# Mamba stage: the D-skip moved from TensorE matmuls to a ScalarE scale and a GpSimd add, 64-column injections merged to 128 columns, and the work slots shifted

## The chip, the cores and the metric

The kernel runs on one core of a Trainium2 chip. The metric is the device time of one execution in microseconds (us), as the median of several runs.

## The reference, cut to what matters

Four Mamba layers, an FFN with FP4-rounded operands, an attention block and the FFN again run over `x[8, 256, 128]`. The change touches only the Mamba layers, whose reference is:

```python
xz = einsum('bld,ed->ble', x, in_w); xi, z = split(xz, 2)
xc = silu(causal_depthwise_conv(xi, cw) + cb)              # "u" in the kernel
dt, Bm, Cm = split(einsum('bld,ed->ble', xc, xp_w), [8, 24])
delta = softplus(einsum('blr,dr->bld', dt, dtw) + dtb)
A = -exp(A_log)
# step t:  h = exp(delta_t * A) * h + (delta_t * u_t) * B_t ;  y_t = sum_s h[s] * C_t[s]
y = selective_scan(...) + u * D                            # the skip
y = y * silu(z)
out = einsum('bld,od->blo', y, ow)
```

There are 256 inner channels, 16 states and 8 sequences of 256 steps, all in FP32.

## The kernel before, in words

The Mamba stage works on pairs of sequences. Four layers times four pairs give 16 pair-rounds n. Each round has 16 sub-steps k (global number K = 16n + k): four groups g of four states, two halves h of the channels, two sequences e. The order of the work is written out by hand for each engine as a loop over n and k, and semaphores tie the engines together. One sub-step is:

- **inject** (TensorE, L498): `inject(K + 2)` is issued in step K and waits until scan K is done (two PSUM buffers `inj`). It expands delta·u·B into PSUM with 64x64 tiles of the array: two column groups q, two row groups j, two column halves m, so 8 matmuls. Each FP32 matmul is two records in the trace, so there are 16 records of 256 columns, four at a time.
- **decays** (ScalarE, L682): `decays(K + 3)`, four exponentials; it waits for scan K - 1.
- **scans** (VectorE, L778): four scans, which read `inj` and `decay` and write `hid` (three buffers, so scan K waits for product K - 3).
- **products** (GpSimd, L845): `hid` times the spread rows of C, into `prod`.
- **add_states** (TensorE, L521): in steps k of 0, 1 modulo 4, products of the group before are summed into the PSUM tensor `y` by identity matmuls of 64x64 tiles, 512 columns (16 records a step).

Between these, the next pairs are prepared in fixed slots: `xp` (k=2), `dt` (k=3), `bt` (k=5), `out` of the pair before (k=6), `z` (k=7), `dut` (transposes of delta·u, k=10), `xi` (k=11), `conv` (k=14 and 15, 64x64 tiles) on TensorE; their PSUM banks form a ring of two (class `Ring`), so a matmul waits until ScalarE has read the bank before the last. ScalarE reads them in slots of its own: `silu_u` and `silu_gate` with two table loads (k=1), `read_xp` (k=3, ahead of the decays of that step), `read_dt` (k=4), `softplus` (k=6), `read_bt` (k=7), `read_out` (k=8), `read_z` (k=9), `read_dut` (k=11), `read_xi` (k=12). VectorE does `gating` (y times gate) after scan 3, `clamp` (L766, a min into `soft`) after scan 5 and the end of the softplus (L770) after scan 7. GpSimd computes du = delta·u (`times_u`, L294) after product 7 and, once a layer, `layer_weights` after product 11 (L831, L833).

The skip u·D is done on TensorE (`skip`, L510): four matmuls with diagonal matrices `diag_d`, which open the accumulation in `y` at k=4. GpSimd makes `diag_d` once a layer.

Excerpts of the hand-written order on TensorE and ScalarE:

```python
inject(K + 2)
if part < 2 and K >= 4:
    if k == 4 and part == 0:
        skip(n)
    add_states(G - 1, part)
...
if k == 3 and n + 1 < NPAIR:
    read_xp(n + 1)
decays(K + 3)
if k == 1:
    silu_u(n + 1); silu_gate(n); nc.scalar.preload_act_table_set(EXP_LOG)
```

Of the kernel before, what the change touches and what calls it, by code (L numbers as in the profile page):

```python
# [13 lines left out]
P = 128  # L14
# [11 lines left out]
INNER = 2 * DIM  # L26
# [181 lines left out]
def mamba_stage(core, x, w_xi, w_z, w_xp, w_dt, w_out, chan, ident_in, c_rows, diag_rows):  # L208
# [3 lines left out]
    with ExitStack() as stage:  # L212
# [12 lines left out]
        diag_d = sb("diag_d", [P, 2, HALVES, HALF])  # L225
# [6 lines left out]
        delta = sb("delta", [P, 2, HALVES, PT])  # L232
        soft = sb("soft", [P, HALVES, PT])
# [15 lines left out]
        s_taps, s_diag, s_aexp, s_aneg = sem("tap_diagonals"), sem("skip_diagonal"), sem("a_exp"), sem("a_neg")  # L249
# [8 lines left out]
        s_inj, s_dec, s_scan = sem("injected"), sem("decayed"), sem("scanned")  # L258
        s_prod, s_sum, s_skip, s_gated = sem("c_times_h"), sem("states_summed"), sem("skip_added"), sem("gated")
# [37 lines left out]
        with nc.Block(no_gpsimd_drain=True) as block:  # L297
# [87 lines left out]
            def _(t):  # L385
# [97 lines left out]
                def inject(K):  # L483
                    if K >= NSUB:
                        return
                    n, (g, h, e) = K // SUBS, sub(K % SUBS)
                    need(t, s_scan, K - 1)
                    if K % SUBS == 0:
                        ring.wait_read(t, "dut1", n)
                    if K % 4 == 0:  # L490
                        t.wait_ge(s_bd[K // 4 % 2], (K // 8 + 1) * 16)
                    for q in range(2):
                        for j in range(2):
                            rows = slice(j * HALF, (j + 1) * HALF)
                            at = j * BANK + q * HALF * SG
                            for m in range(2):
                                chans = q * INNER + h * P + m * HALF
                                last = nc.tensor.matmul(inj[m * HALF:(m + 1) * HALF, K % 2, at:at + HALF * SG],  # L498
                                                        du_t[rows, n % 2, e, chans:chans + HALF], b_diag[rows, K // 4 % 2, e * 2 + q, :],
                                                        start=True, stop=True)  # L500
                    last.then_inc(s_inj, 1)

                def skip(n):
                    need(t, s_gated, n)
                    t.wait_ge(s_diag, lay(n) + 1)
                    ring.wait_read(t, "conv1", n)
                    for i in range(2):
                        rows = slice(i * HALF, (i + 1) * HALF)
                        for h in range(HALVES):
                            last = nc.tensor.matmul(y[h * HALF:(h + 1) * HALF, i * BANK:(i + 1) * BANK], diag_d[rows, lay(n) % 2, h, :],  # L510
                                                    u[rows, n % 2, h, :], start=True, stop=False, skip_group_check=True)
                    last.then_inc(s_skip, 1)

                def add_states(G, part):
                    if part == 0:
                        t.wait_ge(s_prod, 4 * G + 4)
                    for s in (2 * part, 2 * part + 1):
                        for i in range(2):
                            rows = slice(i * HALF, (i + 1) * HALF)
                            for h in range(HALVES):  # L520
                                last = nc.tensor.matmul(y[h * HALF:(h + 1) * HALF, i * BANK:(i + 1) * BANK], ident[rows, rows],  # L521
                                                        prod[rows, G % 2, h, s, :], start=False, stop=(G % 4 == 3 and s == SG - 1),
                                                        skip_group_check=True)
                    if part:
                        last.then_inc(s_sum, 1)
# [21 lines left out]
                for n in range(NPAIR):  # L547
                    for k in range(SUBS):
                        K = n * SUBS + k
                        inject(K + 2)  # L550
                        G, part = K // 4, k % 4
                        if part < 2 and K >= 4:
                            if k == 4 and part == 0:
                                skip(n)
                            add_states(G - 1, part)
                        if n + 1 < NPAIR:
                            if k == 2:
                                xp(n + 1)
# [21 lines left out]
            def _(a):  # L580
# [27 lines left out]
                def silu_u(n):  # L608
                    for h in range(HALVES):
                        kind = f"conv{h}"  # L610
                        if h == 0:
                            need(a, s_skip, n - 1)
# [93 lines left out]
                read_xi(1)  # L706
                for K in range(3):
                    decays(K)
                for n in range(NPAIR):
                    for k in range(SUBS):  # L710
                        K = n * SUBS + k
                        if k == 3 and n + 1 < NPAIR:
                            read_xp(n + 1)
                        decays(K + 3)
                        if k == 1:
# [4 lines left out]
                        if n + 1 < NPAIR:  # L720
                            if k == 4:
                                read_dt(n + 1)
                            if k == 6:
                                softplus(n + 1)
                            if k == 7:
                                read_bt(n + 1)
                            if k == 9:
                                read_z(n + 1)
                            if k == 11:
                                read_dut(n + 1)  # L730
                        if k == 8 and n and not last_layer(n - 1):
                            read_out(n - 1)
                        if k == 12 and n + 2 < NPAIR:
# [90 lines left out]
            def _(p):  # L824
                def layer_weights(la):
# [6 lines left out]
                    for h in range(HALVES):  # L832
                        last = nc.gpsimd.tensor_scalar(diag_d[:, b, h, :], ident_pair[:, :], ch[:, b, h, DSKIP:DSKIP + 1], None, ALU.mult)  # L833
                    last.then_inc(s_diag, 1)
# [1021 lines left out]
```

## Time and profile before

| | |
|---|---|
| median of 3 runs | 1143.46 us (1141.92 to 1144.36) |
| profiled execution, own time | 1143.46 us |
| span of the profile | 1141.7 us, mean granted TensorE clock 0.927 |
| busy: TensorE, VectorE | 970.5 us (85%), 948.4 us (83%) |
| busy: ScalarE, GpSimd | 769.8 us (67%), 774.8 us (68%) |
| Mamba stage, in the trace | up to the last add into `resid` at 770 us |

The shares are averages over stages with different limits; the Mamba stage takes the first two thirds of the span and repeats one round 16 times, so it is read round by round. A row of the time line gives start, duration, engine, line, operation, tiles and shapes, count of merged instructions, and in brackets the idle time just before it with what ended it. For TensorE the start of one block to the start of the next is the time it really takes up; the durations of the blocks overlap, because the array is pipelined.

### The profile page before, as it was taken

The page shows a single profiled execution, that of the slowest core. Times are in us where ns is not written, and L with a number is a line of the kernel's source. Part 1 is how long each engine was busy: PE and PEld are TensorE (multiplying, and loading weights), DVE is VectorE, ACT ScalarE, POOL GpSimd, SP SyncE. Part 2 cuts the span into 40 slices and gives each one's busy share as a digit, 9 for nine tenths or more (in the row PEclk, how much of TensorE's full clock was granted, in tenths as well). Part 3 has the DMA queues.
Part 4 walks back from the last instruction along what each step waited for, and adds up shares of the span by engine and source line. Part 5 has one row for each costly group of instructions (what it writes and reads, how often), then busy time and mean ns, then how long its engine had stood idle before and what let it go on. Part 6 is the DMA issues. An engine that isn't in the chain of part 4 may idle for free. (4 is left out here: it accounts for less than half of the span.)

```text
span 1141.7 us, 25505 instructions
## 1 busy us (share of the span) xinstructions
PE 970.5 (85%) x9849; PEld 514.2 (45%) x9849; DVE 948.4 (83%) x1737; ACT 769.8 (67%) x1690; POOL 774.8 (68%) x425
## 2 busy tenths in 40 slices
PE   5799999999999999999999998871774999998375
PEld 2344444444434444444444444431453666675254
DVE  3599999999999999999999999969891456664995
ACT  4888889889898888897988878813331245544332
POOL 1488988989989889889898898963341123322252
PEclk9999999999999999999999999985786599998788
DMA  6554444435443436353445443307201011000001
GB/s 241 175 181 132 150 133 149 149 105 199 128 150 131 149 115 197 121 168 125 139 140 158 123 159 115 130 1 158 31 1 19 1 20 20 13 9 2 0 1 38
DMA packets 65420, 119.17 MB, mean 104 GB/s; under 512 B 40004, under 2 KB 46980, under 8 KB 56324
## 3 DMA queue, kind: packets, MB, share of 16 engines
q1 hardware_dynamic: 65300, 117.54, 33.1%
q8 instruction: 79, 1.29, 0.5%
q14 instruction: 41, 0.34, 0.1%
HBM read 109.13 MB, written 6.29 MB: 101 GB/s over the span
## 5 line engine op out<-in xcount | busy, mean ns | idle before, releaser
L845 POOL TENSOR_TENSOR prod<-hid,c_rep 128x1024 f32<-128x1024 f32 x256 | 612.8, 2428 | 97.0 <-DVE hid L778 96.9
L778 DVE TENSOR_TENSOR_SCAN hid<-decay,acc 128x256 f32<-128x256 f32 x1024 | 609.9, 664 | 37.4 <-PE acc L498 33.9
L682 ACT ACTIVATE decay<-delta,a_neg 128x255 f32<-128x255 f32 x1024 | 428.0, 497 | 60.6 <-DVE hid L778 60.2
L498 PE MATMUL acc<-b_diag,du_t 64*64 64x256 f32 x4096 | 273.9, 383 | 35.5 <-DVE hid L778 35.5
L521 PE MATMUL ring<-prod,ident 64*64 64x512 f32 x2048 | 245.2, 594 | 4.4 <-POOL prod L845 3.8
L498 PEld LDWEIGHTS acc<-b_diag,du_t 64*64 64x64 f32 x4096 | 145.9, 133 | 199.5 <-issue 114.5
L1661 POOL TENSOR_SCALAR_AFFINE_SELECT att_probs<-att_probs 128x512 f32<-128x512 f32 x64 | 40.6, 634 | 133.2 <-ACT att_probs L1705 133.2
L521 PEld LDWEIGHTS ring<-prod,ident 64*64 64x64 f32 x2048 | 78.2, 134 | 103.2 <-issue 82.2
L1705 ACT ACTIVATE att_probs<-acc 128x384 f32<-128x384 f32 x128 | 55.8, 488 | 78.9 <-PE acc L1472 78.9
L413 PE MATMUL ring<-xpad,diag_cw 64*64 64x512 f32 x512 | 60.5, 589 | 1.0 <-ACT xpad L606 0.9
L1470 PE MATMUL acc<-att_qk 17*128 17x256 f32 x256 | 56.6, 460 | 0.5 <-ACT att_probs L1705 0.4
L902 POOL TENSOR_TENSOR ffn_h_value<-ffn_h,ffn_h_inv 128x704 f32<-128x704 f32 x16 | 23.5, 1472 | 45.4 <-DVE ffn_h_value L925 30.3
L1599 DVE TENSOR_REDUCE att_npk<-ring 128x2 f32<-128x256 f32 x64 | 27.0, 423 | 31.8 <-PE ring L1461 31.8
L916 ACT ACTIVATE ffn_h_step<-ffn_h_step,ffn_minus_step 128x704 f32<-128x704 f32 x16 | 14.1, 882 | 57.4 <-DVE ffn_h_step L910 57.4
L1462 PE MATMUL ring<-att_qk 17*128 17x256 f32 x256 | 52.4, 474 | 0.2
L766 DVE TENSOR_SCALAR soft<-delta 128x1024 f32<-128x1024 f32 x16 | 38.7, 2418 | 16.4 <-ACT delta L643 16.4
L1182 PE MATMUL acc<-wdT,ffn_hqT 128*128 128x128 f32 (+1 forms) x192 | 30.6, 318 | 23.8 <-ACT ffn_hqT L1225 16.6
L1164 PE MATMUL ring<-wgT,ffn_xqT 128*128 128x352 f32 x64 | 31.3, 578 | 15.8 <-ACT ffn_silu L1219 11.4
L1600 DVE TENSOR_REDUCE att_npk<-ring 128x2 f32<-128x512 f32 x64 | 43.7, 682 | 0.0
L1607 DVE TENSOR_TENSOR att_qk<-att_qk,acc 128x256 f32<-128x256 f32 x32 | 13.4, 419 | 34.1 <-PE acc L1495 34.1
L1182 PEld LDWEIGHTS acc<-wdT,ffn_hqT 128*128 128x128 f32 (+1 forms) x192 | 27.2, 223 | 28.0 <-ACT ffn_hqT L1225 20.3
L475 PE MATMUL ring<-yg,wo 128*128 128x512 f32 x48 | 28.7, 729 | 11.1 <-ACT b_t L636 11.1
(166 smaller groups left out, 1349.5 us busy)
## 6 DMA issues: line engine op xcount, KB each, us to landing
c_rep<-c_rows SPq DMA_DIRECT2D x64, 1024.0 KB, 4.8
b_diag<-diag_rows SPq DMA_DIRECT2D x64, 512.0 KB, 3.8
diag_rows<-prod SPq DMA_DIRECT2D x2, 2048.0 KB, 10.6
att_qk<-in_pos_q SPq DMA_DIRECT2D x4, 768.0 KB
att_qk<-att_dense SPq DMA_DIRECT2D x32, 64.0 KB
att_qk<-in_pos_k SPq DMA_DIRECT2D x4, 288.0 KB
resid<-in_x SPq DMA_DIRECT2D x4, 256.0 KB, 3.1
c_rows<-bc SPq DMA_DIRECT2D x64, 8.0 KB, 1.5
```

What stands on the lines that cost most here:

```text
L413: last = nc.tensor.matmul(ring.bank(f"conv{i}", n)[h * HALF:(h + 1) * HALF, :], diag_cw[rows, lay(n) % 2, h, k, :], xpad[rows, h, :, k:k + ...
L498: last = nc.tensor.matmul(inj[m * HALF:(m + 1) * HALF, K % 2, at:at + HALF * SG], du_t[rows, n % 2, e, chans:chans + HALF], b_diag[rows, K ...
L521: last = nc.tensor.matmul(y[h * HALF:(h + 1) * HALF, i * BANK:(i + 1) * BANK], ident[rows, rows], prod[rows, G % 2, h, s, :], start=False, ...
L682: last = nc.scalar.activation(decay[:, K % DECAYS, s, 1:], delta[:, n % 2, h, e * SEQ + 1:(e + 1) * SEQ], ACT.Exp, scale=a_neg[:, lay(n) % ...
L778: last = nc.vector.tensor_tensor_scan(hid[:, K % HIDS, s, :], decay[:, K % DECAYS, s, :], rows[:, s, :], 0.0, ALU.mult, ALU.add)
L845: nc.gpsimd.tensor_tensor(prod[:, K // 4 % 2, h, :, at], hid[:, K % HIDS, :, :], c_rep[:, g, :, at], ALU.mult).then_inc(s_prod, 1)
L1182: last = nc.tensor.matmul(down_bank[:, i * P:(i + 1) * P], hqT[0:FK[j], k % 2, j, i * P:(i + 1) * P], core.wdT[0:FK[j], j, :], start=(j == ...
L1462: return nc.tensor.matmul(out[:, P:SPAN], q[:, P:], k, start=False, stop=True, skip_group_check=True)
L1470: nc.tensor.matmul(out[:, 0:SEQ], k[:, 0:P], q, start=True, stop=True)
L1600: last = nc.vector.tensor_reduce(npk[:, g % 2, 1, at], score_bank(u)[:, :, P:SPAN], AX, ALU.max, negate=True)
L1661: nc.gpsimd.affine_select(at, at, [[0, 4], [1, P]], ALU.is_ge, zero, base=0, channel_multiplier=-1).then_inc(s_causal, 1)
L1705: banks.read(nc.scalar.activation(probs[:, g % 3, js[i], 0:SPAN], banks.bank(f"t{i}", u)[:, 0:SPAN], ACT.Exp, scale=SCALE), f"t{i}", u)
```

## The change

- `skip` on TensorE, `diag_d` and its making on GpSimd are gone. Instead ScalarE writes `u_skip = D * u` (`scale_skip`, two copies of 128x512 with a scale) in slot k=13 for the next pair (for pair 0 ahead of the loop), and GpSimd adds `u_skip` of half h into `prod` of state 0 after products 1 and 3 (`skip(n, h)`, two adds of 128x512). The first `add_states` of a pair then opens the accumulation in `y`, and waits for both adds and for `gating` of the pair before.
- `inject` no longer splits the 128 channels into two halves m: 4 matmuls (8 records) with a stationary operand of 64 rows by 128 columns instead of 8 (16 records) of 64 by 64. The moving operand keeps its 256 columns.
- Slots: TensorE `dut` from k=10 to 9, `xi` from both in k=11 to one each in k=10 and 11. ScalarE `silu_u`, `silu_gate` from k=1 to 0; `read_xp` still at k=3, now behind the decays of that step; `read_bt` from k=7 to 6, ahead of `softplus`; `read_z` 9 to 8, `read_dut` 11 to 10, `read_out` 8 to 7, `read_xi` 12 to 11. GpSimd `times_u` from after product 7 to after product 8.

```diff
                         for j in range(2):
                             rows = slice(j * HALF, (j + 1) * HALF)
                             at = j * BANK + q * HALF * SG
-                            for m in range(2):
-                                chans = q * INNER + h * P + m * HALF
-                                last = nc.tensor.matmul(inj[m * HALF:(m + 1) * HALF, K % 2, at:at + HALF * SG],
-                                                        du_t[rows, n % 2, e, chans:chans + HALF], b_diag[rows, K // 4 % 2, e * 2 + q, :],
-                                                        start=True, stop=True)
+                            last = nc.tensor.matmul(inj[:, K % 2, at:at + HALF * SG], du_t[rows, n % 2, e, q * INNER + h * P:q * INNER + (h + 1) * P],
+                                                    b_diag[rows, K // 4 % 2, e * 2 + q, :], start=True, stop=True)
-                def skip(n):
...
                 def add_states(G, part):
                     if part == 0:
                         t.wait_ge(s_prod, 4 * G + 4)
+                        if G % 4 == 0:
+                            t.wait_ge(s_skip, 2 * (G // 4 + 1))
+                            need(t, s_gated, G // 4)
...
-                            if k == 4 and part == 0:
-                                skip(n)
                             add_states(G - 1, part)
...
-                            if k == 10:
+                            if k == 9:
                                 dut(n + 1)
...
-                        if n + 2 < NPAIR and k == 11:
-                            xi(n + 2, 0)
-                            xi(n + 2, 1)
+                        if n + 2 < NPAIR and k in (10, 11):
+                            xi(n + 2, k - 10)
...
+                def scale_skip(n):
+                    ring.wait_read(a, "conv1", n)
+                    need(a, s_skip, 2 * n)
+                    for h in range(HALVES):
+                        last = nc.scalar.activation(u_skip[:, h, :], u[:, n % 2, h, :], ACT.Copy, scale=ch[:, lay(n) % 2, h, DSKIP:DSKIP + 1])
+                    last.then_inc(s_du_skip, 1)
...
-                        if k == 3 and n + 1 < NPAIR:
-                            read_xp(n + 1)
                         decays(K + 3)
-                        if k == 1:
+                        if k == 0:
                             if n + 1 < NPAIR:
                                 silu_u(n + 1)
                             silu_gate(n)
                             nc.scalar.preload_act_table_set(EXP_LOG)
                         if n + 1 < NPAIR:
+                            if k == 3:
+                                read_xp(n + 1)
                             if k == 4:
                                 read_dt(n + 1)
                             if k == 6:
+                                read_bt(n + 1)
                                 softplus(n + 1)
-                            if k == 7:
-                                read_bt(n + 1)
...
+                            if k == 13:
+                                scale_skip(n + 1)
...
+                def skip(n, h):
+
+                    p.wait_ge(s_prod, n * SUBS + 2 * h + 2)
+                    at = prod[:, n * SG % 2, h, 0, :]
+                    p.wait_ge(s_du_skip, n + 1)
+                    nc.gpsimd.tensor_tensor(at, at, u_skip[:, h, :], ALU.add).then_inc(s_skip, 1)
+
...
                         products(K)
-                        if k == 7 and n + 1 < NPAIR:
+                        if k in (1, 3):
+                            skip(n, k // 2)
+                        if k == 8 and n + 1 < NPAIR:
                             times_u(p, nc.gpsimd, n + 1)
```

## Rows read from the trace of the kernel before

**Rows 1.** Busy us in one stretch of the Mamba stage, with count, clock, DMA.

```profile
core 0: us, PE busy (x) PEld busy (x) DVE busy (x) ACT busy (x) POOL busy (x), PEclk, DMA share, GB/s
350.00:400.00 50.00, 47.51 (x526) 22.14 (x528) 47.71 (x76) 43.80 (x98) 44.84 (x20) 1.00 0.46 150
```

**Rows 2.** All gatings; then VectorE's time line, the gating of round 15.

```profile
L787 DVE TENSOR_TENSOR yg<-ring,gate x16: 1198/1199/1225, 94.4 to 766.2; 128x1024 f32<-128x1024 f32 x16
...
727.54 1.20 DVE L787 TENSOR_TENSOR yg<-ring,gate 128x1024 f32<-128x1024 f32 x1
```

**Rows 3.** Time line of TensorE in round 7.

```profile
359.38 1.90 PE L413 MATMUL ring<-xpad,diag_cw 64*64 64x512 f32 x16
361.10 1.04 PE L498 MATMUL acc<-b_diag,du_t 64*64 64x256 f32 x16
361.96 1.90 PE L521 MATMUL ring<-prod,ident 64*64 64x512 f32 x16
...
366.26 1.04 PE L498 MATMUL acc<-b_diag,du_t 64*64 64x256 f32 x16
367.23 1.08 PE L432 MATMUL ring<-u,wx 128*64 128x256 f32 x8
368.25 1.09 PE L498 MATMUL acc<-b_diag,du_t 64*64 64x256 f32 x16
369.27 1.13 PE L453 MATMUL ring<-bc,wd 8*128 8x256 f32 x8
...
378.36 1.09 PE L498 MATMUL acc<-b_diag,du_t 64*64 64x256 f32 x16 [1.18 <-DVE hid L778]
...
380.46 1.98 PE L475 MATMUL ring<-yg,wo 128*128 128x512 f32 x4 [1.01 <-ACT b_t L636]
382.38 1.09 PE L498 MATMUL acc<-b_diag,du_t 64*64 64x256 f32 x16
```

**Rows 4.** Time line of ScalarE in round 7.

```profile
361.38 1.28 ACT L615 ACT_TABLE_LOAD   x1 [0.17 <-PE ring L413]
...
364.90 1.28 ACT L719 ACT_TABLE_LOAD   x1
366.20 1.71 ACT L682 ACTIVATE decay<-delta,a_neg 128x255 f32<-128x255 f32 x4
368.42 0.38 ACT L627 ACTIVATE bc<-ring 128x256 f32<-128x256 f32 x1 [0.52 <-PE ring L432]
368.70 3.28 ACT L682 ACTIVATE decay<-delta,a_neg 128x255 f32<-128x255 f32 x8
371.89 1.54 ACT L643 ACTIVATE delta<-ring,ch 128x256 f32<-128x256 f32 x4
...
380.24 0.25 ACT L636 ACTIVATE b_t<-ring 128x32 f32<-128x32 f32 x2
```

**Rows 5.** Time line of VectorE in round 7.

```profile
373.45 2.52 DVE L766 TENSOR_SCALAR soft<-delta 128x1024 f32<-128x1024 f32 x1 [0.49 <-ACT delta L643]
375.90 4.72 DVE L778 TENSOR_TENSOR_SCAN hid<-decay,acc 128x256 f32<-128x256 f32 x8
```

**Rows 6.** Time line of GpSimd in round 7, then of round 9.

```profile
370.73 4.70 POOL L845 TENSOR_TENSOR prod<-hid,c_rep 128x1024 f32<-128x1024 f32 x2 [1.07 <-DVE hid L778]
378.38 5.65 POOL L845 TENSOR_TENSOR prod<-hid,c_rep 128x1024 f32<-128x1024 f32 x2 [2.96 <-DVE hid L778]
...
384.00 2.51 POOL L294 TENSOR_TENSOR du<-delta,u 128x512 f32<-128x512 f32 x2
386.46 18.66 POOL L845 TENSOR_TENSOR prod<-hid,c_rep 128x1024 f32<-128x1024 f32 x8
...
485.23 1.08 POOL L831 TENSOR_TENSOR diag_cw<-ident_pair,ch 128x512 f32<-128x512 f32 x1
```

**Rows 7.** Groups by line and shape up to 870 us: busy us, mean ns, idle before.

```profile
L498 PE MATMUL acc<-b_diag,du_t 64*64 64x256 f32 x4096 | 273.9, 383 | 35.5 <-DVE hid L778 35.5
...
L615 ACT ACTIVATE u<-ring,ch 128x512 f32<-128x512 f32 x32 | 20.2, 683 | 0.2
...
L510 PE MATMUL ring<-u,diag_d 64*64 64x512 f32 x128 | 16.6, 589 | 0.0
```

More of the change, by code:

```diff
@@ L224, in mamba_stage @@
         wd = sb("wd", [P, 2, INNER])
-        diag_d = sb("diag_d", [P, 2, HALVES, HALF])
         wo = sb("wo", [P, 2, HALVES, DIM])
@@ L232, in mamba_stage @@
         delta = sb("delta", [P, 2, HALVES, PT])
+        u_skip = sb("u_skip", [P, HALVES, PT])
         soft = sb("soft", [P, HALVES, PT])
@@ L248, in mamba_stage @@
         s_w, s_wxi, s_chan = sem("weights_loaded"), sem("in_proj_loaded"), sem("channels_loaded")
-        s_taps, s_diag, s_aexp, s_aneg = sem("tap_diagonals"), sem("skip_diagonal"), sem("a_exp"), sem("a_neg")
+        s_taps, s_aexp, s_aneg = sem("tap_diagonals"), sem("a_exp"), sem("a_neg")
         s_stats, s_mom, s_log0, s_rstd, s_norm = (sem(f"mamba_{n}") for n in ("stats", "moments", "logvar", "rstd", "normed"))
@@ L258, in mamba_stage @@
         s_inj, s_dec, s_scan = sem("injected"), sem("decayed"), sem("scanned")
+        s_du_skip = sem("skip_scaled")
         s_prod, s_sum, s_skip, s_gated = sem("c_times_h"), sem("states_summed"), sem("skip_added"), sem("gated")
@@ L495, in inject @@
                             at = j * BANK + q * HALF * SG
-                            for m in range(2):
-                                chans = q * INNER + h * P + m * HALF
-                                last = nc.tensor.matmul(inj[m * HALF:(m + 1) * HALF, K % 2, at:at + HALF * SG],
-                                                        du_t[rows, n % 2, e, chans:chans + HALF], b_diag[rows, K // 4 % 2, e * 2 + q, :],
-                                                        start=True, stop=True)
-                    last.then_inc(s_inj, 1)
-                def skip(n):
[L504 to L512, printed above, removed]
+                            last = nc.tensor.matmul(inj[:, K % 2, at:at + HALF * SG], du_t[rows, n % 2, e, q * INNER + h * P:q * INNER + (h + 1) * P],
+                                                    b_diag[rows, K // 4 % 2, e * 2 + q, :], start=True, stop=True)
+                    last.then_inc(s_inj, 1)
                 def add_states(G, part):
@@ L521, in add_states @@
                                 last = nc.tensor.matmul(y[h * HALF:(h + 1) * HALF, i * BANK:(i + 1) * BANK], ident[rows, rows],
-                                                        prod[rows, G % 2, h, s, :], start=False, stop=(G % 4 == 3 and s == SG - 1),
+                                                        prod[rows, G % 2, h, s, :], start=(G % 4 == 0 and s == 0), stop=(G % 4 == 3 and s == SG - 1),
                                                         skip_group_check=True)
@@ L611, in silu_u @@
                         if h == 0:
-                            need(a, s_skip, n - 1)
+                            need(a, s_du_skip, n - 1)
                             need(a, s_du, n - 1)
@@ L706, in _ @@
                 read_xi(1)
+                scale_skip(0)
                 for K in range(3):
@@ L723, in _ @@
                             if k == 6:
+                                read_bt(n + 1)
                                 softplus(n + 1)
-                            if k == 7:
-                                read_bt(n + 1)
-                            if k == 9:
+                            if k == 8:
                                 read_z(n + 1)
-                            if k == 11:
+                            if k == 10:
                                 read_dut(n + 1)
-                        if k == 8 and n and not last_layer(n - 1):
+                            if k == 13:
+                                scale_skip(n + 1)
+                        if k == 7 and n and not last_layer(n - 1):
                             read_out(n - 1)
-                        if k == 12 and n + 2 < NPAIR:
+                        if k == 11 and n + 2 < NPAIR:
                             read_xi(n + 2)
@@ L831, in layer_weights @@
                     nc.gpsimd.tensor_tensor(diag_cw[:, b], one, taps, ALU.mult).then_inc(s_taps, 1)
-                    for h in range(HALVES):
-                        last = nc.gpsimd.tensor_scalar(diag_d[:, b, h, :], ident_pair[:, :], ch[:, b, h, DSKIP:DSKIP + 1], None, ALU.mult)
-                    last.then_inc(s_diag, 1)
                 def products(K):
```

## The prediction

> **What bounds the kernel now.** I first read the busy time of one 50 us stretch of the Mamba stage: TensorE 47.5, VectorE 47.7, ScalarE 43.8, GpSimd 44.8 [rows 1]. All four engines are near full, so no share names the bound, and the round has to be walked. The gatings come once a round: from 94.4 to 727.54 lie 14 rounds, 45.2 us each [rows 2]. A quiet round is 44.74 us (I read it from round 7 to round 8, whose rows repeat; a layer's weights on GpSimd and a drop of the clock lengthen others).
>
> In the time lines of round 7 I follow what ends each wait. I start where TensorE and GpSimd both waited for VectorE: the end of scan 6. The scans 6 and 7 begin at 375.90 and take 4.72 together, so scan 6 ends at 378.31, and injection 8 starts at 378.36 [rows 3, 5]. Call this moment T6. The round then has three links.
>
> - **Link A, TensorE, T6 to the end of `conv`.** `out` starts at 380.46 after 1.01 us of waiting for ScalarE's `b_t` [rows 3]; from there TensorE is back to back. Where a summing or `conv` block stands beside the injection it needs 1.72 + 0.86 = 2.58 us a step (359.38, 361.10, 361.96 [rows 3]) against about 2.34 for four scans (half of 4.72 less the overlap [rows 5]), so VectorE waits. `conv` ends at 359.38 + 1.90 = 361.28, in the next round 406.02: link A is 27.7 us.
> - **Link B, ScalarE, from there to the end of `read_dt`.** The table load starts at 361.38, 0.17 after that wait; then two silus and a second table load to 366.18, decays, `read_xp`, eight decays, `read_dt` to 373.43 [rows 4]: 12.15 us, of which 0.52 are a wait for `xp`.
> - **Link C, VectorE.** The clamp starts at 373.45 and takes 2.52, though GpSimd's products end at 370.73 + 4.70 = 375.43, and the clamp 0.54 after them [rows 5, 6]. So it stood behind GpSimd's product. Scan 6 follows.
>
> **The change, part by part.**
>
> *`skip` off TensorE.* 128 records of 512 columns in 16 rounds [rows 7], 8 a round, four at a time, are two waves of 0.43 (a quarter of 1.72), 0.86 us a round. They stood at k=4, between `dt` and T6, where TensorE still idles 1.18 before injection 8 [rows 3]. Gain on the path: nothing. What comes in its place on TensorE is a wait for the second add, behind which injection 7 stands; scan 7 is due after the clamp, so about 2 us of it is covered.
>
> *The two copies on ScalarE at k=13.* The nearest row is the silu of the same size, 0.68 each [rows 7], 1.3 us a round. ScalarE is idle 6.2 of 50 us [rows 1], and at k=13 its decays are those of a scan three steps ahead, so they may come 1.3 late. Cost nothing; 1.3 a round without that cover. The one ahead of the loop lies beside `conv` of pair 1.
>
> *The two adds on GpSimd.* 128x512 with two inputs costs half of 2.51 [rows 6], plus a wait on its own product: 1.4 each, 2.8 a round. GpSimd idles 2.96 before product 6 and 1.07 before product 4 [rows 6]: the adds fit, but nothing is left. From T6: products 6 and 7 take 5.65, product 8 2.33, `times_u` 2.46, thirteen products of 2.33 (18.66/8) 30.3, adds 2.8 [rows 6], small waits 0.6: product 5 of the next round ends 44.1 after T6. A clamp that starts before this ends at 44.1 + 0.54, scan 6 at 44.6 + 2.4 = 47.0. Only if the clamp comes before product 5 starts (41.8) can it go 2.3 earlier.
>
> By the Trainium skill, SBUF — State Buffer, Who interferes with whom, VectorE in a two-port mode and GpSimd exclude each other for a whole instruction; the clamp's 0.54 behind the product [rows 5, 6] agrees.
>
> *Injection with 128 columns.* The stream is the same: 16 records four at a time or 8 records two at a time are four waves of 0.215. `dt`, with 128 columns in two row groups, has 8 records in 1.13 against 1.04 to 1.09 for the injection [rows 3], so I take the two tiles to overlap. What is new is a change of tile shape against the 64x64 blocks beside it. In the rows each change of shape costs: injection to `xp` is 0.97 instead of 0.86 (gap 0.11); `xp` to injection 1.02, so 0.11 again and 0.05 for the first wave, whose weights aren't there yet (1.09 instead of 1.04); before a 128-column block that first wave is 0.09 (1.13) [rows 3]. A 128-column injection between 64x64 blocks is then 0.11 + 0.09 + 0.11 + 0.05 = 0.35 longer. All changes seen here alter the rows of the tile; 64x64 to 64x128 alters only the columns, and no row shows that. Bounds: 0 and 0.35. I take 0.35, as `xp`, which alters only the rows, pays like those that alter both.
>
> By the Trainium skill, TensorEngine Tiling (Array Packing), Key Properties, a change of tiling mode drains the array, a change of tile doesn't, and 64x64 and 64x128 are two modes. That is the case with 0.35; without the rule it would be the case with 0.
>
> *Link A after.* `read_bt` ahead of `softplus` lets `out` start 1.07 after T6 instead of 2.10: minus 1.03. Steps 6 and 7 (already beside other shapes) plus 0.1; step 8 plus 0.3; steps 9 to 11 plus 0.7 (0.35 once, `xi` split into two blocks, so one more change each way 0.2, first waves 0.15); step 12 plus 0.3; 13 to 15 plus 1.05. Sum plus 1.4, `conv` ends 29.1 after T6. `times_u` ends 10.9 after T6, `dut` would come at 11.9: hidden, by 1 us.
>
> *Link B after.* With `silu_u` at k=0 the decays of step 1 no longer fill the wait for `conv` (it can't be earlier than scan 15 allows); they and those of steps 2 and 3 (5.0 together) stand behind it, and `read_xp` behind them. Table and silus 4.9 after the wait, 5.0, 0.4, decays 1.7, `read_dt` 1.5 [rows 4] give 13.5 instead of 12.15, plus 1.3. `dt` on TensorE is then 2.5 late, and the `c_store` on SP with it, and the next group of diagonals behind that; both are due steps later. `xp` is done before it is read.
>
> *Sum of a round.* `read_dt` ends 29.1 + 13.5 = 42.6 after T6, after 41.8, so the clamp meets product 5: the round is 47.0, against 45.2 on average. Fourteen rounds: 1.8 x 14 = 25. In three of them `diag_cw` (1.04 [rows 6]) moves product 5: plus 3. Round 0 (the adds before its clamp) 1, round 15 (eight summing steps with 0.35, half under VectorE) 1.5, rounds 13 and 14, where `z` waits for the add into `resid` and the chain starts later, 2.5 (my estimates from the same terms). Together 33: 1143.46, the profiled execution's own time and also the median, becomes **1176 us**.
>
> **The rivals.**
>
> - *The column change costs nothing* (other side). Place: the ten steps with a 64x64 block. Link A is then 27.1 (the split of `xi` stays), `read_dt` ends at 40.6, before 41.8: the clamp slips in ahead of product 5 and T6 comes at 44.5. Rounds save 0.7 of 45.2, in all 9.8, less 2.4 for the weights and 4 in the rounds at the ends: about 1140. It decides below about 0.25 a step. For it: the row groups stay as they are; against it: `xp`.
> - *A part of the price*, or ScalarE alone late: `read_dt` near 41.8, rounds fall on either side of product 5: 1146 to 1165.
> - *Two 64x128 tiles don't overlap.* Injection 1.72 instead of 0.86: 0.86 x 16 x 16 = 220 more than the forecast, near 1396. `dt` speaks against.
> - *GpSimd is later than summed* (adds at 1.6, the clamp in each round behind a product and product 7 behind the softplus), or the clock drops in the new wait of TensorE for `dt` (1.7 us a round by link B): 1 us a round more, 1192.
>
> **How the numbers follow.** Forecast 0.60 (its own range 1166 to 1184), no price 0.21, part 0.11, later still 0.07, no overlap 0.01. The range 1138 to 1188 leaves out half of "no price" and most of the last two. Within 0.2% (2.3 us) a measurement can't tell this kernel from an unchanged one. Faster 0.19 and same 0.02 come from "no price", same 0.04 from "part", slower 0.75 from the rest.
>
> **What would show it.** Right: `add_states` starts about 1.07 after its injection and the injection 1.81 after the block ahead; `out` follows injection 8 without a wait; decays of step 1 after the second table load; GpSimd idle before product 6 near 2.9 only because T6 is late, and the clamp 0.54 behind product 5. Wrong: steps with summing still 2.58 apart, or a clamp that runs ahead of product 5, or a new wait of TensorE for `s_skip` that moves scan 7.

## The result and the profile after

The changed kernel takes **1195.5 us** (median of 4 runs, 1194.45 to 1196.18) against 1143.88 (4 runs, 1141.92 to 1144.36): ratio 1.0454, 95% interval 1.0436 to 1.0472. It is 52 us slower, where 33 were forecast and the range ended at 1188. The profiled execution took 1195.5 itself; its span is 1193.8, its mean granted clock 0.919. The kernels further down ran in three batches, each with the kernel before beside it (medians 1147.03, 1148.88 and 1144.12); a ratio compares executions of one batch and leaves disturbed ones out, which is why one ratio below, 0.9995, isn't the quotient of its medians.

First the gatings again, of the changed kernel ([rows 2] of before).

```profile
L783 DVE TENSOR_TENSOR yg<-ring,gate x16: 1198/1198/1223, 102.9 to 817.1; 128x1024 f32<-128x1024 f32 x16
...
776.93 1.20 DVE L783 TENSOR_TENSOR yg<-ring,gate 128x1024 f32<-128x1024 f32 x1
```

They split the 52.1 us of span as follows. Forecast is what my sum had for each part.

| part | before | after | more | forecast |
|---|---|---|---|---|
| up to the first gating | 94.4 | 102.9 | 8.5 | 1 |
| 14 intervals | 45.22 each | 48.14 each | 40.9 | 30.5 |
| last pair (to the last gating) | 38.7 | 40.2 | 1.5 | 1.5 |
| behind the last gating | 375.5 | 376.7 | 1.2 | 0 |

The intervals aren't alike. I took the 13 rounds from T6 to T6 (T6 is the end of scan 6, as in the prediction) between 114.4 and 742.5, and sorted them by one thing: when the end of the softplus on VectorE was done in the round's own beginning.

| end of softplus, after T6 | rounds | length | `conv` ends after T6 |
|---|---|---|---|
| 3.5 us (on time) | 4 | 45.2 to 48.4, mean 46.8 | 29.0 in three, 30.5 in one |
| 5.8 to 6.9 us (late) | 9 | 47.5 to 50.1, mean 49.0 | 31.2 in seven, 32.2 in two |

A round of the first kind. Time line of TensorE, then ScalarE, VectorE and GpSimd of the changed kernel around T6 = 454.57 ([rows 3 to 6] of before).

```profile
447.01 1.13 PE L454 MATMUL ring<-bc,wd 8*128 8x256 f32 x8 [1.30 <-ACT bc L621]
448.07 1.13 PE L497 MATMUL acc<-b_diag,du_t 64*128 64x256 f32 x8
449.14 1.95 PE L511 MATMUL ring<-prod,ident 64*64 64x512 f32 x16
451.02 1.13 PE L497 MATMUL acc<-b_diag,du_t 64*128 64x256 f32 x8
452.08 1.95 PE L511 MATMUL ring<-prod,ident 64*64 64x512 f32 x16
453.96 0.30 PE L443 MATMUL ring<-ident,bc 16*128 16x16 f32 x4
454.63 1.14 PE L497 MATMUL acc<-b_diag,du_t 64*128 64x256 f32 x8 [0.37 <-DVE hid L774]
455.69 1.98 PE L476 MATMUL ring<-yg,wo 128*128 128x512 f32 x4
```

```profile
454.35 0.29 ACT L630 ACTIVATE b_t<-ring 128x32 f32<-128x32 f32 x2 [1.37 <-PE ring L443]
454.52 1.06 ACT L643 ACTIVATE soft<-soft 128x1024 f32<-128x1024 f32 x1
```

```profile
452.16 4.72 DVE L774 TENSOR_TENSOR_SCAN hid<-decay,acc 128x256 f32<-128x256 f32 x8
456.81 1.29 DVE L766 TENSOR_TENSOR delta<-delta,soft 128x1024 f32<-128x1024 f32 x1
...
496.70 2.41 DVE L762 TENSOR_SCALAR soft<-delta 128x1024 f32<-128x1024 f32 x1 [0.91 <-ACT delta L637]
```

```profile
454.65 5.67 POOL L838 TENSOR_TENSOR prod<-hid,c_rep 128x1024 f32<-128x1024 f32 x2 [2.96 <-DVE hid L774]
...
492.67 1.27 POOL L846 TENSOR_TENSOR prod<-prod,u_skip 128x512 f32<-128x512 f32 x1
493.90 4.67 POOL L838 TENSOR_TENSOR prod<-hid,c_rep 128x1024 f32<-128x1024 f32 x2
```

The reader is to see four things. A step with a summing block is 452.08 - 449.14 = 2.94 long. `out` follows injection 8 without a wait. The clamp ends at 499.11, which is 0.54 after product 5 (493.90 + 4.67 = 498.57). And ScalarE waited 1.37 for `bt`, so the softplus behind it reached VectorE at 456.81, about 0.2 us before product 7 could start (product 6 of 2.36 us ends at 457.01).

A round of the second kind, the same places around T6 = 405.48, and the stretch 399.7 to 403.1 by itself (start:end, length, busy us of the engines with counts, PEclk, DMA share, GB/s).

```profile
397.94 1.13 PE L454 MATMUL ring<-bc,wd 8*128 8x256 f32 x8 [1.30 <-ACT bc L621]
399.00 1.41 PE L497 MATMUL acc<-b_diag,du_t 64*128 64x256 f32 x8
400.34 3.31 PE L511 MATMUL ring<-prod,ident 64*64 64x512 f32 x16
403.58 1.13 PE L497 MATMUL acc<-b_diag,du_t 64*128 64x256 f32 x8
404.65 1.95 PE L511 MATMUL ring<-prod,ident 64*64 64x512 f32 x16
406.52 0.30 PE L443 MATMUL ring<-ident,bc 16*128 16x16 f32 x4
...
413.70 1.13 PE L497 MATMUL acc<-b_diag,du_t 64*128 64x256 f32 x8 [0.92 <-DVE hid L774]
```

```profile
399.70:403.10 3.40, 3.40 (x21) 0.83 (x18) 2.49 (x3) 3.40 (x10) 2.90 (x2) 0.50 0.52 214
```

```profile
406.91 0.28 ACT L630 ACTIVATE b_t<-ring 128x32 f32<-128x32 f32 x2 [3.00 <-PE ring L443]
407.08 1.06 ACT L643 ACTIVATE soft<-soft 128x1024 f32<-128x1024 f32 x1
```

```profile
409.35 1.96 DVE L766 TENSOR_TENSOR delta<-delta,soft 128x1024 f32<-128x1024 f32 x1 [1.57 <-ACT soft L645]
411.24 9.34 DVE L774 TENSOR_TENSOR_SCAN hid<-decay,acc 128x256 f32<-128x256 f32 x16
```

Behind the wait of 1.30 for `dt` the granted clock is 0.50 (1.2 GHz) for 3.4 us, and the summing block takes 403.58 - 400.34 = 3.24 instead of 1.88. `bt` is then 1.04 after T6 instead of 0.61 before it. `read_bt` waits for it (3.00), the softplus waits behind `read_bt`, and its end on VectorE comes 3.87 after T6 and lies behind product 7. Scan 8 starts 5.76 after T6, not 3.45. Injection 10 waits for it (0.92), `conv` ends at 31.2 instead of 29.0, and the round is 49.1.

In three rounds, those in which GpSimd makes the weights of the next layer, the clamp comes ahead of product 5. VectorE, then GpSimd, time line of the changed kernel:

```profile
156.57 0.72 DVE L762 TENSOR_SCALAR soft<-delta 128x1024 f32<-128x1024 f32 x1 [0.91 <-ACT delta L637]
```

```profile
154.38 5.15 POOL L838 TENSOR_TENSOR prod<-hid,c_rep 128x1024 f32<-128x1024 f32 x2
```

The weights push product 5 to 156.7, just behind the clamp (156.57), which then takes 0.72 instead of 2.41; the round is 45.2 instead of 46.9.

Last, the window of [rows 1] in the changed kernel, and groups of its whole span (scans, injections, the adds, the end of the softplus; busy us, mean ns, idle before, as in [rows 7]).

```profile
350.00:400.00 50.00, 48.38 (x342) 21.69 (x338) 42.40 (x70) 40.77 (x92) 44.96 (x22) 0.96 0.40 129
```

```profile
L774 DVE TENSOR_TENSOR_SCAN hid<-decay,acc 128x256 f32<-128x256 f32 x1024 | 606.7, 662 | 69.2 <-PE acc L497 67.2
...
L497 PE MATMUL acc<-b_diag,du_t 64*128 64x256 f32 x2048 | 294.3, 407 | 24.2 <-DVE hid L774 24.2
...
L846 POOL TENSOR_TENSOR prod<-prod,u_skip 128x512 f32<-128x512 f32 x32 | 40.6, 1269 | 2.5
L766 DVE TENSOR_TENSOR delta<-delta,soft 128x1024 f32<-128x1024 f32 x16 | 27.0, 1686 | 18.3 <-ACT soft L645 18.3
```

The same group of scans in the kernel before:

```profile
L778 DVE TENSOR_TENSOR_SCAN hid<-decay,acc 128x256 f32<-128x256 f32 x1024 | 609.9, 664 | 37.4 <-PE acc L498 33.9
```

The scans now wait 67.2 us for injections instead of 33.9, and VectorE is busy 42.4 of 50 instead of 47.7 [rows 1], while TensorE is busy 48.4.

### The profile page after: what moved, and what is told of

Its sections match the earlier page's. It is cut to its first block and busy times, and to the rows that moved or that the text cites. A ratio compares the mean times of both kernels' runs of the same rounds, so it can differ in the third digit from the quotient of the medians.

```text
span 1193.8 us, 21258 instructions
## 1 busy us (share of the span) xinstructions
PE 1026.2 (86%) x7673; PEld 529.2 (44%) x7673; DVE 943.2 (79%) x1737; ACT 781.3 (65%) x1722; POOL 802.9 (67%) x449
## 5 line engine op out<-in xcount | busy, mean ns | idle before, releaser
L838 POOL TENSOR_TENSOR prod<-hid,c_rep 128x1024 f32<-128x1024 f32 x256 | 605.0, 2391 | 117.1 <-DVE hid L774 117.1
L774 DVE TENSOR_TENSOR_SCAN hid<-decay,acc 128x256 f32<-128x256 f32 x1024 | 606.7, 662 | 69.2 <-PE acc L497 67.2
L676 ACT ACTIVATE decay<-delta,a_neg 128x255 f32<-128x255 f32 x1024 | 423.3, 497 | 14.3 <-DVE hid L774 14.1
L497 PE MATMUL acc<-b_diag,du_t 64*128 64x256 f32 x2048 | 294.3, 407 | 24.2 <-DVE hid L774 24.2
L497 PEld LDWEIGHTS acc<-b_diag,du_t 64*128 64x128 f32 x2048 | 179.0, 188 | 201.7 <-issue 116.6
L511 PE MATMUL ring<-prod,ident 64*64 64x512 f32 x2048 | 261.9, 629 | 4.1 <-POOL prod L838 3.4
L511 PEld LDWEIGHTS ring<-prod,ident 64*64 64x64 f32 x2048 | 68.7, 138 | 126.9 <-issue 118.7
L762 DVE TENSOR_SCALAR soft<-delta 128x1024 f32<-128x1024 f32 x16 | 30.3, 1893 | 23.7 <-ACT delta L637 23.7
L664 ACT ACTIVATE du_t<-ring 128x512 f32<-128x512 f32 x32 | 17.5, 595 | 41.6 <-PE ring L467 41.5
L1602 DVE TENSOR_REDUCE att_npk<-ring 128x2 f32<-128x512 f32 x64 | 43.6, 681 | 0.0
L846 POOL TENSOR_TENSOR prod<-prod,u_skip 128x512 f32<-128x512 f32 x32 | 40.6, 1269 | 2.5
L766 DVE TENSOR_TENSOR delta<-delta,soft 128x1024 f32<-128x1024 f32 x16 | 27.0, 1686 | 18.3 <-ACT soft L645 18.3
```

The lines of the kernel that those rows point to most:

```text
L497: last = nc.tensor.matmul(inj[:, K % 2, at:at + HALF * SG], du_t[rows, n % 2, e, q * INNER + h * P:q * INNER + (h + 1) * P], b_diag[rows, ...
L676: last = nc.scalar.activation(decay[:, K % DECAYS, s, 1:], delta[:, n % 2, h, e * SEQ + 1:(e + 1) * SEQ], ACT.Exp, scale=a_neg[:, lay(n) % ...
L774: last = nc.vector.tensor_tensor_scan(hid[:, K % HIDS, s, :], decay[:, K % DECAYS, s, :], rows[:, s, :], 0.0, ALU.mult, ALU.add)
L838: nc.gpsimd.tensor_tensor(prod[:, K // 4 % 2, h, :, at], hid[:, K % HIDS, :, :], c_rep[:, g, :, at], ALU.mult).then_inc(s_prod, 1)
L846: nc.gpsimd.tensor_tensor(at, at, u_skip[:, h, :], ALU.add).then_inc(s_skip, 1)
L1602: last = nc.vector.tensor_reduce(npk[:, g % 2, 1, at], score_bank(u)[:, :, P:SPAN], AX, ALU.max, negate=True)
```

## Experiments

Two theories stood against each other: the price of the tile shape (2.5 us of TensorE a round) makes the round, or the moved slots do (late `dt`, `bt` and softplus). The first four kernels start from the changed one.

**The injection in 64 columns again, all else changed.**

```diff
-last = nc.tensor.matmul(inj[:, K % 2, at:...], du_t[rows, n % 2, e, q * INNER + h * P:...], b_diag[...])
+for m in range(2):
+    last = nc.tensor.matmul(inj[m * HALF:(m + 1) * HALF, K % 2, at:...], du_t[rows, n % 2, e, chans:chans + HALF], b_diag[...])
```

> The changed kernel with one part undone: the injection is split again into 64 columns (16 records), all else stays. If the change of tile shape between injection and 64x64 blocks is what costs (0.35 us in each of ten steps of a round), summing steps are 2.58 to 2.65 us apart again instead of 2.94, conv ends about 27 us after scan 6 instead of 29.0, and the time falls to 1140 to 1160 us. If the slots, the GpSimd adds or the clock cost most by themselves, it stays above 1180 us.

Measured 1188.81 us (ratio 1.0347, 1.0312 to 1.0383). The price is gone (the steps are 2.58 again) and little is won: 7 us by the medians, 12 by the ratios (1.0347 for 1.0454), and in the 14 intervals nothing (48.10 each for 48.14). TensorE, then VectorE, time line of this kernel:

```profile
390.40 1.90 PE L514 MATMUL ring<-prod,ident 64*64 64x512 f32 x16
392.11 1.04 PE L499 MATMUL acc<-b_diag,du_t 64*64 64x256 f32 x16
392.98 1.90 PE L514 MATMUL ring<-prod,ident 64*64 64x512 f32 x16
```

```profile
392.47 4.72 DVE L777 TENSOR_TENSOR_SCAN hid<-decay,acc 128x256 f32<-128x256 f32 x8
397.63 3.09 DVE L769 TENSOR_TENSOR delta<-delta,soft 128x1024 f32<-128x1024 f32 x1 [0.45 <-ACT soft L648]
```

T6 is 394.87; the end of the softplus comes 2.76 after it, behind product 7, and takes 3.09 instead of 1.28. It is late in each of the 13 rounds, TensorE waits 2.27 us for `dt` in nearly all, and the clock falls to half around that wait in 11. So without the shape price the moved slots and the skip together make the kernel 3.5% slower: the first theory falls as the only cause.

**`read_bt` behind `softplus`.**

```diff
 if k == 6:
-    read_bt(n + 1)
     softplus(n + 1)
+    read_bt(n + 1)
```

> The changed kernel with read_bt behind softplus in slot k=6 instead of ahead of it. If in the rounds of 49.1 us the softplus on ScalarE stood behind TensorE's bt (read_bt waited 3.00 us, VectorE 1.57 us for the softplus), VectorE's end of the softplus comes at 2.2 us after scan 6 in every round, and about 1 us is saved in some eight rounds: near 1187 us. If that wait was covered by something else, 1195 us as before.

Measured 1190.59 (1.0382, 1.0362 to 1.0402). The end of the softplus starts at 2.23 in 10 of the 13 rounds, but the clock falls to half in 12 of them, and `out` then comes late with `bt` (2.34 after T6 instead of 1.12). The 49.1 rounds become 48.1 and the 46.9 ones go too, so the 14 intervals are 48.19 each: in the rounds nothing is won. The first gating comes at 97.1 instead of 102.9: of the 8.5 us lost ahead of it, 5.8 hang on this order.

**`read_xp` ahead of the decays of step 3 again** (so `dt` earlier), **and with it `silu_u`, `silu_gate` at k=1 again.**

```diff
+if k == 3 and n + 1 < NPAIR:
+    read_xp(n + 1)
 decays(K + 3)
...
-    if k == 3:
-        read_xp(n + 1)
```

> The changed kernel with read_xp ahead of the decays of step 3, as it was before the change. dt then comes about 1.6 us earlier. If TensorE's wait for dt is what lets the clock fall to half in six rounds, and what makes bt late, the half-clock stretches between 100 and 750 us are gone, all rounds take about 46.9 us, and the time is near 1175 us. If the drops come from elsewhere, it stays at 1190 to 1196 us.

> As a_xp_before_decays, and silu_u and silu_gate back in slot k=1. By the forecast's link B read_dt then ends about 12.2 us after conv instead of 13.1 to 13.5, 41.2 us after scan 6, just ahead of GpSimd's product 5 (41.8), so the clamp can slip in ahead of it: rounds of 44.6 to 45.5 us, 1145 to 1160 us. If the clamp still meets product 5, the rounds stay at 46.9 us and the time at 1175 us although link B is shorter.

Measured 1184.67 (1.0332, 1.0307 to 1.0357) and 1184.8 (1.0326, 1.0305 to 1.0346): the slot of the silus makes no difference. In the second of them ScalarE waits for `xp` (next row), so TensorE's `xp` holds link B up where the silus don't.

```profile
386.65 0.38 ACT L621 ACTIVATE bc<-ring 128x256 f32<-128x256 f32 x1 [1.45 <-PE ring L433]
```

With `read_xp` moved, `dt` comes 8.9 before T6 and is not waited for, and the end of the softplus is on time in 11 of the 13 rounds. The 14 intervals are 47.61 each, 7.5 us less in all. Yet four rounds are 48.55. TensorE of the first kernel in one of these:

```profile
395.47 0.30 PE L443 MATMUL ring<-ident,bc 16*128 16x16 f32 x4
397.53 1.26 PE L497 MATMUL acc<-b_diag,du_t 64*128 64x256 f32 x8 [1.76 <-DVE hid L774]
398.72 3.51 PE L476 MATMUL ring<-yg,wo 128*128 128x512 f32 x4
402.16 1.14 PE L497 MATMUL acc<-b_diag,du_t 64*128 64x256 f32 x8
```

The idle time has moved to the wait for scan 6, and the half clock (0.50 from 398.4 to 401.8) with it: `out` takes 3.44 instead of 1.92.

**One part at a time on the kernel before.** First the 128-column injection alone, then the skip alone (the two copies on ScalarE, the two adds on GpSimd, TensorE's `skip` gone), then the slots alone (the slot lines of the diff, without `scale_skip`).

> The kernel before with one part of the change alone: 128-column injections. If each injection between 64x64 blocks costs 0.35 us more (link A about 2.2 us longer, xp 0.7 more behind it, read_dt at 42.8 us after scan 6 instead of 39.9), rounds are about 47 us and the time 1170 to 1180 us, nearly the whole loss of the change. If the price of the shape is mostly covered, as splitting the injection again in the changed kernel (only 7 us back) could be read, it stays below 1155 us.

> The kernel before with the skip alone moved: ScalarE scale at k=13, two GpSimd adds, no skip matmuls, no diagonal; all slots as before. By the forecast GpSimd's added 2.8 us fit in its idle time and the clamp comes ahead of product 5: rounds of 44.5 us, 1140 to 1152 us. If the adds push the clamp or the end of the softplus behind a product in every round (VectorE's 1.3 us become 3.3), rounds are 46.5 us and more and the time is above 1165 us.

> The kernel before with all the new slots of the change alone (silu at k=0, read_xp behind the decays of step 3, read_bt ahead of softplus at k=6, dut at 9, xi over 10 and 11, times_u at 8 and so on), skip still on TensorE, injection in 64 columns. If the late dt and bt hold up the softplus (its last step reaches VectorE later than 2.39 us after scan 6, behind product 7, and ends at 5.85), rounds are 46.5 us and more and the time is 1165 to 1180 us. If the slots only hurt together with the GpSimd adds, it stays near 1145 us.

| alone | measured | ratio (interval) | rounds |
|---|---|---|---|
| injection | 1181.38 | 1.0286 (1.0251 to 1.0321) | 49.4 once, then 47.8, all alike |
| skip | 1163.94 | 1.0125 (1.0086 to 1.0163) | 44.0 early, later 46.2 to 47.7 |
| slots | 1183.75 | 1.0334 (1.0291 to 1.0376) | 46.8 to 48.8, once 49.6 |

The injection alone is a clean case. `conv` ends 30.23 after T6 instead of 27.7, `read_dt` at 43.3, the clamp behind product 5. TensorE, time line:

```profile
379.41 1.95 PE L518 MATMUL ring<-prod,ident 64*64 64x512 f32 x16
381.29 1.13 PE L496 MATMUL acc<-b_diag,du_t 64*128 64x256 f32 x8
382.36 1.95 PE L518 MATMUL ring<-prod,ident 64*64 64x512 f32 x16
```

The step is 382.36 - 379.41 = 2.95 against 2.58 [rows 3], and the round is 47.79 instead of 44.74: `conv` is 2.5 later, `read_dt` another 0.9 behind it (13.07 after `conv` instead of 12.15), and the clamp is 0.4 shorter (2.13 instead of 2.53). The slots alone make TensorE wait 2.27 for `dt`, at half clock behind it, with scan 8 at 6.55 after T6 in most rounds. The skip alone brings the clamp ahead of product 5 (1.27 us instead of 2.52), so T6 comes earlier against ScalarE's order of work, and ScalarE reads `bt` 3.19 after T6 instead of 1.92; `out` waits 2.26 for it and takes 2.67 instead of 1.9, at half clock. The parts sum to 1.0286 + 1.0125 + 1.0334 - 3 = 0.0745, and all three together cost 0.0454. They don't add. Each alone opens a wait at another place: injection alone has the clamp behind product 5 and the end of the softplus on time (2.23), the skip alone has both on time and `bt` late, the slots alone have `dt` and the end of the softplus late. How the three overlap when together was not taken apart.

**Before with `read_bt` at k=6 behind the softplus; then with `read_dt` also ahead of the decays of step 4.**

```diff
 if k == 6:
     softplus(n + 1)
-if k == 7:
     read_bt(n + 1)
```

```diff
+if k == 4 and n + 1 < NPAIR:
+    read_dt(n + 1)
 decays(K + 3)
...
-if k == 4:
-    read_dt(n + 1)
```

> The kernel before with read_bt moved from slot k=7 to k=6, behind softplus, alone. out then starts 1.0 us after scan 6 instead of 2.15, and TensorE's chain to conv is 1 us shorter. If that chain is the bound, rounds are 43.7 us and the time is 1127 to 1133 us. If GpSimd or VectorE take it back (the clamp behind product 5), 1140 us and more.

> b_bt_early with read_dt ahead of the decays of step 4 besides. The clamp is then ready when scan 5 ends, before GpSimd starts product 5 (39.0 us after scan 6). If a clamp that asks first runs in 0.7 us instead of 2.5, it is 1.8 us shorter and TensorE's bt (42.9) becomes the next limit: rounds of 43.2 us instead of 44.3, 1118 to 1126 us. If the clamp's length isn't a matter of that order, 1136 to 1140 us as b_bt_early.

Measured 1138.66 (0.9914, 0.9886 to 0.9941) and **1126.52 (0.984, 0.9812 to 0.9868): the second beats both kernels.** In the first, `out` starts at 1.08 after T6 and `conv` ends 27.3 after it, but the clamp still meets product 5 and rounds are 44.3. In the second the clamp comes before product 5. VectorE, then GpSimd, time line of the second:

```profile
405.33 0.78 DVE L765 TENSOR_SCALAR soft<-delta 128x1024 f32<-128x1024 f32 x1
406.02 4.72 DVE L777 TENSOR_TENSOR_SCAN hid<-decay,acc 128x256 f32<-128x256 f32 x8
411.37 2.89 DVE L769 TENSOR_TENSOR delta<-delta,soft 128x1024 f32<-128x1024 f32 x1 [0.63 <-ACT soft L651]
```

```profile
403.18 5.16 POOL L844 TENSOR_TENSOR prod<-hid,c_rep 128x1024 f32<-128x1024 f32 x2 [1.07 <-DVE hid L777]
408.51 4.68 POOL L844 TENSOR_TENSOR prod<-hid,c_rep 128x1024 f32<-128x1024 f32 x2 [0.17 <-DVE hid L777]
```

The clamp takes 0.78, product 5 gives way to it (two products in 5.16, not 4.70 [rows 6]), T6 is 43.63 after the last one in nearly every round. Part is given back: the end of the softplus now lies behind product 7 (2.89).

**The same order of slots in the changed kernel,** first with the split injection, `read_xp` ahead of the decays and `read_bt` behind the softplus; then `read_dt` ahead of the decays besides; then all three moves with the merged injection.

> The changed kernel with the injection split again, read_xp ahead of the decays of step 3 and read_bt behind softplus. In a_split_injection the last softplus step reached VectorE 2.7 to 6 us after scan 6, later than 2.39 where GpSimd starts product 7, and ended at 5.85 us instead of 3.52. If that order decides, it is back at 2.24 to 3.52 here, scan 8 starts at 3.45, rounds are 44.5 to 45.5 us and the time is 1145 to 1158 us. If what a_split_injection lost comes from the adds or the slots of silu, it stays at 1180 us and more.

> a_split_softplus_on_time with read_dt ahead of the decays of step 4. There, rounds fell into two kinds, 44.2 us with the clamp ahead of product 5 and 46.6 to 48.0 us with the clamp behind it. With the clamp 1.7 us earlier all should be of the first kind: 1130 to 1140 us, which GpSimd's own 44 us a round bound. If the long rounds come from the half clock itself, 1145 us and more remain.

> The same three moves of ScalarE slots (read_xp and read_dt ahead of the decays, read_bt behind softplus), with the injection in 128 columns as in the change. Against a_split_clamp_early it shows what the wider injection costs when VectorE's two steps are no longer behind GpSimd: TensorE is the bound, so by 0.35 us in ten steps 2.5 to 3.5 us a round, 35 to 50 us more than a_split_clamp_early (1165 to 1185 us). If the shape's price is then covered by GpSimd's 44 us a round, less than 15 us more.

| kernel | measured | ratio (interval) | rounds |
|---|---|---|---|
| split, softplus on time | 1153.06 | 0.9995 (0.9956 to 1.0033) | 44.2, and 46.6 to 48.0 |
| split, clamp early | 1141.69 | 0.9967 (0.9946 to 0.9988) | 42.9 to 46.7, mean 44.9 |
| merged, clamp early | 1170.86 | 1.0221 (1.018 to 1.0263) | 45.9 to 48.4, mean 47.0 |

The executions of the first lie between 1138.23 and 1156.7 us, and its profile is of the longest. In it, rounds differ by the order of clamp and product 5: clamp asked for at 41.07, product 5 at 41.29, round 44.2; clamp at 43.00, product 5 from 42.70, round 48.0. With the three moves, the changed kernel with its merged injection costs 1170.86, and with the split one 1141.69. The difference of these two, 29 us or 2.5%, is what the merged injection costs in this order of work; the mean round is 47.0 against 44.9. The merged kernel's VectorE, time line:

```profile
385.56 1.10 DVE L762 TENSOR_SCALAR soft<-delta 128x1024 f32<-128x1024 f32 x1
...
392.02 2.80 DVE L766 TENSOR_TENSOR delta<-delta,soft 128x1024 f32<-128x1024 f32 x1 [0.72 <-ACT soft L645]
```

The clamp is now ahead of product 5, but the end of the softplus lies behind product 7 in 11 of the 13 rounds (3.0 after T6, 2.80 long, `conv` again at 31.2 or later). In the split kernel with the clamp early, the skip's adds leave GpSimd no air. The stretch 350 to 400 of the split kernel with the clamp early, then of the kernel before with the clamp early:

```profile
350.00:400.00 50.00, 47.51 (x532) 22.23 (x528) 47.91 (x77) 44.98 (x101) 49.47 (x23) 1.00 0.44 149
```

```profile
350.00:400.00 50.00, 48.61 (x552) 22.80 (x546) 48.34 (x78) 44.73 (x95) 46.11 (x22) 1.00 0.49 154
```

GpSimd is busy 49.47 of 50 there and 46.11 without the adds; a quiet round is 44.2 against 43.6. The two kernels differ in some slots too, so the 0.6 isn't shown to be the adds' alone.

## Why the prediction missed

The direction was right, the size was not: 52 us instead of 33. Step by step:

- **Change of tile shape, 0.35 a step: right.** Steps of 2.94 for 2.58. The eight records overlap (1.13 us), so "tiles don't overlap" is out. A change that alters only the columns costs what one that alters the rows does; the row of `xp` was a fair stand-in. By the Trainium skill, TensorEngine Tiling (Array Packing), Key Properties, a change of tiling mode drains the array: the 0.36 agrees.
- **Link A, 29.1 after T6: right where nothing was late** (29.0 in three of four such rounds); the same price alone on the kernel before gave 30.23 against the 30.1 that this sum makes without the gain of `out`.
- **Link B, 13.5: 13.1, for one of two reasons.** `read_dt` ends at 42.1 after T6 instead of 42.6. My reason was the silus' slot, and the slots alone do give 13.1 where the skip alone, with the old slots, gives 12.15. But the injection alone, also with the old slots, gives 13.07: ScalarE then waits longer for `xp`, as it does with the silus' slot back (1.45 us, where the kernel before had 0.52). I didn't have this second reason, and with it the silus' slot made no difference to the time.
- **Clamp behind product 5, round of 47.0: right** in the quiet rounds (46.87 and 46.89), and so were product 5's end, 44.0 after T6 against 44.1, the 1.5 for the last pair and the 1.4 for an add (1.27).
- **The step that failed: `dt` on TensorE "2.5 late" was put at nothing ("due steps later"), and so "`read_bt` ahead of `softplus` lets `out` start 1.07 after T6" was taken as a gain of 1.03 in every round.** TensorE waits 1.30 us for `dt` in every round (the rival on the clock had 1.7), and in six of the 13 a stretch at half clock follows. `bt` is then 1.7 us later (3.3 in two of them). `out` starts 1.12 after T6 in five rounds, and 2.3 to 4.0 after it in eight. I also never asked what is queued behind `read_bt` on ScalarE: the softplus, behind it the end of the softplus on VectorE, behind that scan 8. The slack there is 0.2 us, against product 7, and it is used up in nine rounds: in the six with half clock, in two in which the clamp had slipped ahead of product 5, so T6 came early and `bt` began 1.0 after it, and in one in which the softplus' end came at 2.50 instead of 2.23. Each costs 2.2 us of `conv`'s end (3.2 in two), 9 x 2.2 + 2 = 22 us.
- **Which part of the step costs the time.** With `read_bt` behind `softplus` and nothing else moved, the intervals stay as long (48.19 each for 48.14): the softplus is freed, but `bt` is late behind the half clock in 12 rounds. With `dt` early and nothing else moved they are 47.61 each. So in the rounds the wait for `dt` weighs more than the order of the two reads, which shows at the start (below). Neither move alone comes down to 1176 (1190.59 and 1184.67); both together with the merged injection and without the third move were not run. With the split injection they were: together they took the changed kernel from 1.0347 to 0.9995.
- **The layer's weights: plus 3 in three rounds forecast, about 5 less measured.** The sum took product 5 to come later and the clamp behind it. But the later product 5 lets the clamp in ahead of it: those rounds are 45.2, 47.5 and 47.5, against 46.9, 49.1 and 49.1 for others with the same beginning. This hid part of the loss. The 13 rounds took 628.0 us, where the sum had 13 x 47.0 + 3 + 2.5 = 616.5. Counted from quiet rounds of 46.87: 22 more for the late softplus ends, 5 less in these three rounds, 1.5 more in the last of the 13, where `z` waits for the add into `resid`.
- **The rival with the clock drop,** given 0.07 and priced at 1 us a round, described this loss, and its 1192 was nearly the result. The other half of that rival, adds of 1.6 on GpSimd, did not come (1.27).
- **The start: 1 forecast, 8.5 measured.** The clock was at half from 55.0 to 61.8 and the end of the softplus for pair 1 started at 68.13; with `read_bt` behind `softplus` it started at 64.14, and the loss was 2.7 (97.1).
- **"The column change costs nothing" would have been wrong with its own condition met.** I priced it at 1140; the kernel with the price gone measured 1188.81. The late softplus and the half clock are enough. The lower end of the range stood on this sum, with the same missing wait.

The three moves of read slots take the wait for `dt` and nearly all of the half clock away: 1195.5 becomes 1170.86, with one stretch at half clock from 75 to 750 us. They don't restore the rounds of the forecast: their 46.8 come from a clamp ahead of product 5 and a softplus' end behind product 7. Why the clock falls behind the same wait of 1.30 in six rounds and not in the others (447.01) stays open, as does what moved the softplus by 0.27 us in the one round.

## What to carry to other kernels

When a read is moved ahead of another on an in-order engine, price the wait of everything behind it, and write down the slack in us, also against the instruction of the other engine that takes the shared port next. Two engines that exclude each other make a round jump: here 0.2 us more or less in a clamp or a softplus end is about 2 us of round, so parts of a change don't add. A delay can even shorten a round, as the layer's weights did. A small move of an early instruction can be worth more than a rewrite: `read_bt` behind the softplus and `read_dt` ahead of four decays gave 0.984, and no kernel with the skip on GpSimd came below 0.9967. A matmul block that has fewer records but changes the tile shape beside its neighbours was dearer in this loop, which alternates them: by 33 us alone, by 29 us with the three moves, and by 7 to 12 us where other waits covered it.

## What the runs showed of the hardware that was not expected

- An alternation of 64x64 and 64x128 tiles costs 0.36 us per pair of changes (2.94 against 2.58), though the rows of the tile stay.
- The same 128x1024 clamp takes 0.78 us if it asks before GpSimd's product (405.33) and 2.41 if it asks behind it (496.70); the end of the softplus 1.29 (456.81) or 2.89 (411.37). The order in which they ask decides. By the Trainium skill, SBUF — State Buffer, Who interferes with whom, one of the two holds the port for a whole instruction: both pairs agree.
- The clock fell to half for 3.4 us behind idle times of TensorE of 1.30 (397.94), 1.76 (397.53 of the kernel with `read_xp` moved) and 2.26 us (the skip alone), in other rounds for 6.8 us, and not behind the 1.30 at 447.01. In the kernel before it did not fall behind the 1.18 and 1.01 of round 7 [rows 3], but did behind 1.19 and 1.00 in round 13 (from 651.5 to 654.9). So in these runs the length of the idle time alone did not tell whether it falls.
